# Two load queues and a new order of the work ahead of the first expert

### What does this kernel compute?

```
x = x + mlstm(layernorm(x), ctx, ctx)      # 4 heads of 32, sequences of 64 tokens
    ig, fg = gates of [q, k, v]; cums = cumsum(log_sigmoid(fg))
    log_D = cums_i - cums_j + ig_j, masked; D = exp(log_D - max_log_D)
    C = (q k^T / sqrt(32)) * D
    h = C / (max(|sum C|, exp(-max_log_D)) + 1e-6) v; per-head norm
x = x + ffn(layernorm(x))                  # 8 experts of 128 -> 256 -> 128, top 2 of 8
    moe_out = sum of weighted experts, then moe_out @ expm(gens[i]), i = 0..2
    mixed with a dense GELU branch by a sigmoid gate
```

### Which lines change?

SP's queue keeps the loads of the first tile, gets `el[1]` and `er[1]` from GpSimd's queue behind the decay rows of batch 0, and loses the seven other loads to ScalarE's queue, where they are issued ahead of ScalarE's first work. On ScalarE, `exp_transposed(1)`, `query_heads(1)` and two of the `weights_high` come later or between other steps. On VectorE the decay rows of the first batch go ahead of `query_norm(1)`, the series terms of groups 1 and 0 are spread over later places, and `norm_apply(0)` and `norm_low(0)` go ahead of `exp_join(0)` and `series_transposed` with `decayed(1)`. On TensorE `gates_t(0)`, the transposes, `exponents(0)`, `scores(1)`, `exp_join(0)` and `exp_turn` change places.

```diff
--- before.py
+++ after.py
@@ -365,6 +365,8 @@
             return bank[:, 0:NH * NB[i]]
 
 
+        x_tiles = x.rearrange("p (t c) d -> p t c d", c=C)
+
         block = stack.enter_context(nc.Block())
 
 
@@ -388,21 +390,18 @@
                 sp.wait_ge(s_res, t + 1)
                 sp.dma_start(out[:, C * t:C * t + C], res[:, t]).then_inc(s_out, 16)
 
-            x4 = x.rearrange("p (t c) d -> p t c d", c=C)
-            load_tiles(xs, x4, 0, s_x)
+            def fixed_rows(i):
+                n = slice(0, NB[0]) if i == 0 else slice(NB[0], N)
+                sp.dma_start(el[i][:, :, :], el_in[:, n]).then_inc(s_fixed[i], 16)
+                sp.dma_start(er[i][:, :, :, :], er_in[:, :, n]).then_inc(s_fixed[i], 16)
+
+            load_tiles(xs, x_tiles, 0, s_x)
             sp.dma_start(fst[:, :], first).then_inc(s_first, 16)
             load_tiles(cT, ctx_t, 0, s_c)
-            load_tiles(xs, x4, 1, s_x)
-            sp.dma_start(gmat[:, :, :, :], gens).then_inc(s_gens, 16)
-            load_tiles(cT, ctx_t, 1, s_c)
-            sp.dma_start(el[0][:, :, :], el_in[:, 0:NB[0]]).then_inc(s_fixed[0], 16)
-            sp.dma_start(er[0][:, :, :, :], er_in[:, :, 0:NB[0]]).then_inc(s_fixed[0], 16)
+            fixed_rows(0)
             load_tiles(vbd, ctx_v, 0, s_v)
-            sp.dma_start(w1f[:, :, :], w1).then_inc(s_w1, 16)
-            sp.dma_start(prm[:, :], params).then_inc(s_params, 16)
             decay_rows(0)
-            load_tiles(vbd, ctx_v, 1, s_v)
-            sp.dma_start(w2s[:, :, :], w2).then_inc(s_w2, 16)
+            fixed_rows(1)
             decay_rows(1)
             for t in range(TILES):
                 store(t)
@@ -494,8 +493,6 @@
             g.memset(xbd[:, TILES // 2:TILES], 0.0).then_inc(s_zeros, 1)
             query_rstd(0)
             scan_rows()
-            g.dma_start(el[1][:, :, :], el_in[:, NB[0]:N]).then_inc(s_fixed[1], 16)
-            g.dma_start(er[1][:, :, :, :], er_in[:, :, NB[0]:N]).then_inc(s_fixed[1], 16)
             query_rstd(1)
             for i in (1, 0):
                 series_start(i)
@@ -645,7 +642,18 @@
                 act.wait_ge(s_zs, t + 1)
                 a.activation(zt[:, :], zs[:, :], ACT.Tanh, bias=hgcb[:, 0:1], scale=0.5).then_inc(s_zt, 1)
 
+            def load_later_tiles(dest, src, done):
+                t0, t1 = BATCHES[1]
+                act.dma_start(dest[:, t0:t1], src[:, t0:t1]).then_inc(done[1], 16)
+
             a.preload_act_table_set("natural_log_exp_and_others")
+            load_later_tiles(xs, x_tiles, s_x)
+            act.dma_start(gmat[:, :, :, :], gens).then_inc(s_gens, 16)
+            load_later_tiles(cT, ctx_t, s_c)
+            act.dma_start(w1f[:, :, :], w1).then_inc(s_w1, 16)
+            act.dma_start(prm[:, :], params).then_inc(s_params, 16)
+            act.dma_start(w2s[:, :, :], w2).then_inc(s_w2, 16)
+            load_later_tiles(vbd, ctx_v, s_v)
             transposed(0)
             act.wait_ge(s_zeros, 2)
             query_heads(0)
@@ -654,19 +662,19 @@
             exp_transposed(0)
             transposed(1)
             exp_power(1)
-            exp_transposed(1)
-            least_normalizer(0)
             transposed(2)
             transposed(3)
-            query_heads(1)
+            least_normalizer(0)
             decay(0)
+            exp_transposed(1)
             weights_high(0)
             weights_high(1)
             log_sigmoid(1)
+            weights_high(2)
             head_squares(0)
+            weights_high(3)
             head_rstd(0)
-            weights_high(2)
-            weights_high(3)
+            query_heads(1)
             least_normalizer(1)
             norm_rstd(0)
             decay(1)
@@ -808,7 +816,7 @@
             def exp_join(i):
 
                 dve.wait_ge(s_exp_ps, NROT * (SERIES - 1 - i))
-                dve.wait_ge(s_poly_v, GROUP - 1 + 2 * (GROUPS - 1))
+                dve.wait_ge(s_poly_v, GROUP - 1 + 2 * (GROUPS - 1 - i))
                 scale = COEFF[GROUP * (i + 1)] / COEFF[GROUP * i]
                 v.scalar_tensor_tensor(out=tm[:, i], in0=product_u if i == 1 else product, scalar=scale, in1=poly[:, i],
                                        op0=ALU.mult, op1=ALU.add).then_inc(s_exp_t, 1)
@@ -1009,7 +1017,8 @@
             def first_tile():
 
                 yield from heads(0)
-                yield from pause(3)
+                series_term(0, 2)
+                yield from pause(2)
                 head_variance(0)
                 yield
                 exp_join(1)
@@ -1030,25 +1039,25 @@
             gate_weights()
             query_stats(1)
             gate_bias(0)
+            together(chain(running(0), decay_rows(0)))
             query_norm(1)
-            together(chain(running(0), decay_rows(0)))
             query_norm(2)
             query_norm(3)
             for k in range(1, GROUP):
                 series_term(2, k)
-            for i in (1, 0):
-                for k in range(2, GROUP):
-                    series_term(i, k)
             decayed(0)
             gate_bias(1)
+            for k in range(2, GROUP):
+                series_term(1, k)
             together(first_tile(), second_batch())
             norm_stats(0)
+            series_term(0, 3)
+            norm_apply(0)
             exp_join(0)
             half_gate_bias()
-            norm_apply(0)
+            norm_low(0)
             series_transposed()
             decayed(1)
-            norm_low(0)
             together(first_expert(0))
             exp_square(0)
             together(second_expert(0), heads(1))
@@ -1352,33 +1361,31 @@
             transposes(0)
             warm_up(1, 3)
             gates(0)
-            exp_powers(0)
             gates_t(0)
-            exp_powers(1)
-            exp_powers(2)
             scores(0)
+            each(exp_powers)
+            each(exp_powers_3)
             transposes(1)
-            each(exp_powers_3)
-            gates(1)
-            least_normalizer(0)
             transposes(2)
             transposes(3)
+            least_normalizer(0)
+            gates(1)
+            exponents(0)
             gates(2)
-            exponents(0)
             gates(3)
             values(0)
             gates_t(1)
             each(exp_join, 1)
+            warm_up(FILL, 2)
             scores(1)
-            warm_up(FILL, 2)
-            each(exp_join, 0)
             least_normalizer(1)
             warm_up(FILL, 2)
             exponents(1)
             norm_t(0)
-            each(exp_turn)
+            each(exp_join, 0)
             exponents(2)
             exponents(3)
+            each(exp_turn)
             logits(0)
 
             pe.wait_ge(s_exp_t, SERIES - 1)
```

### Where does the old version spend its time?

One profiled execution on the slowest core, in us unless ns is written; L12 is line 12 of the kernel. 1 busy time (PEld: TensorE's weight loads), 2 busy tenths in 40 slices (PEclk: granted clock), 3 DMA queues, 4 the chain that ended last, 5 costly groups with the idle time before them and its releaser, 6 DMA issues.

```text
span 118.5 us, 2494 instructions; the slowest of 8 cores (115.6 to 118.5 us)
## 1 busy us (share of the span) xinstructions
PE 106.4 (90%) x825; PEld 96.5 (81%) x825; DVE 74.9 (63%) x288; ACT 58.4 (49%) x147; POOL 47.7 (40%) x85
## 2 busy tenths in 40 slices
PE   6969980599996999999999999999999999999770
PEld 6958780497785998999999778999889999899740
DVE  5564984036997794791689773387985566604552
ACT  4065182052517969448766224656526657336220
POOL 7529930034095027478007676201959303400000
PEclk9996798555899999999998899999999999999995
DMA  3888999700000000000000000000010001000011
GB/s 79 199 244 228 287 265 340 306 36 3 4 4 0 6 0 3 0 6 3 0 0 3 6 0 0 0 0 0 7 43 0 0 0 44 11 0 0 6 44 44
DMA packets 2887, 6.58 MB, mean 56 GB/s; under 512 B 432, under 2 KB 1710, under 8 KB 2618
## 3 DMA queue, kind: packets, MB, share of 16 engines
q1 hardware_dynamic: 2682, 5.77, 16.3%
q0 software_dynamic: 192, 0.65, 1.7%
HBM read 5.86 MB, written 0.52 MB: 54 GB/s over the span
## 4 chain that ended last, share of the span: by engine, by line
PE 67%; DVE 14%; DMA 7%; issue 4%; POOL 3%; ACT 1%; SPq 1%; DVEq 0%; POOLq 0%
PE pb L1325 23%; PE pb L1315 7%; DMA er<-least 7%; PE pb L1317 6%; PE pb L1316 6%; PE pa L1188 4%; PE pa L1347 3%; PE pa L1345 2%; PE pa L1230 2%; PE pa L1174 2%; POOL rstd L421 2%; PE pa L1162 2%; PE pa L1295 2%; DVE xbd L1027 1%; PE pb L1162 1%
## 5 line engine op out<-in xcount | busy, mean ns | idle before, releaser
L631 ACT ACTIVATE hT<-pb,prm 128x256 f32<-128x256 f32 x64 | 26.9, 471 | 16.4 <-PE pb L1317 16.1
L1325 PE MATMUL pb<-w2s,hT 128*128 128x128 f32 x256 | 34.0, 277 | 0.0
L1325 PEld LDWEIGHTS pb<-w2s,hT 128*128 128x128 f32 x256 | 31.4, 193 | 0.2 <-ACT hT L631 0.2
L981 DVE SCALAR_TENSOR_TENSOR acc<-pb,wr,acc 128x128 f32<-128x128 f32 x56 | 17.2, 343 | 17.8 <-PE pb L1325 17.7
L1315 PE MATMUL pb<-xnh,w1l 128*128 128x256 f32 x64 | 20.8, 325 | 0.0
L1317 PE MATMUL pb<-xnh,w1h 128*128 128x256 f32 x64 | 18.1, 282 | 0.0
L1316 PE MATMUL pb<-xnl,w1h 128*128 128x256 f32 x64 | 18.0, 282 | 0.0
L1315 PEld LDWEIGHTS pb<-xnh,w1l 128*128 128x128 f32 x64 | 12.2, 191 | 1.1 <-issue 0.8
L1316 PEld LDWEIGHTS pb<-xnl,w1h 128*128 128x128 f32 x64 | 12.2, 191 | 0.0
L1317 PEld LDWEIGHTS pb<-xnh,w1h 128*128 128x128 f32 x64 | 12.1, 189 | 0.0
L476 POOL TENSOR_TENSOR w1l<-w1f,w1h 128x512 fp32r<-128x512 f32 x4 | 5.4, 1375 | 14.0 <-ACT w1h L592 14.0
(11 more groups left out here) (185 smaller groups left out, 213.3 us busy)
## 6 DMA issues: line engine op xcount, KB each, us to landing
w1f<-in_w SPq DMA_DIRECT2D x1, 1024.0 KB, 14.8
w2s<-in_w SPq DMA_DIRECT2D x1, 1024.0 KB, 10.7
vbd<-in_ctx_v SPq DMA_DIRECT2D x1, 792.0 KB, 8.9
out<-res SPq DMA_DIRECT2D x4, 128.0 KB, 1.7
er<-in_er_in POOLq DMA_DIRECT2D x1, 420.0 KB, 15.1
xs<-in_x SPq DMA_DIRECT2D x1, 384.0 KB, 4.7
gmat<-in_gens SPq DMA_DIRECT2D x1, 384.0 KB, 6.2
cT<-in_ctx_t SPq DMA_DIRECT2D x1, 384.0 KB, 7.4
```

What stands on the lines that cost most here:

```text
L631: a.activation(hT[:, e % 2, f, :], pb[:, f, 0:T], ACT.Gelu, bias=b1[:, HF * e + f:HF * e + f + 1]).then_inc(s_h, 1)
L981: ins = v.scalar_tensor_tensor(out=acc[:, par, c, :], in0=product, scalar=weight, in1=acc[:, par, c, :], op0=ALU.mult, op1=ALU.add)
L1325: ins = m.matmul(pb[:, 2 + e % 2, D * c:D * c + D], hT[:, e % 2, f, P * c:P * c + P], w2s[:, HF * e + f, :], start=(f == 0), stop=(f == HF ...
```

### How fast was the old version?

| | before |
|---|---|
| median time of 3 runs (lowest to highest) | 120.75 us (120.69 to 121.32) |
| span of the profiled execution, slowest core (all cores) | 118.5 us (115.6 to 118.5) |
| TensorE matmul busy | 106.4 us, 90% |
| VectorE, ScalarE, GpSimd busy | 74.9, 58.4, 47.7 us |
| DMA moved | 6.58 MB |
| a load of the first tile of x (128 KB), a store of a tile (128 KB), issue to landing | 2.3 us, 1.7 us |

### What was expected?

The prediction took the kernel ahead of the first expert to be bound by latency, in a chain of waits through the first tile's decay rows. Terms -5.0 - 0.5 - 1.0 + 2.6 = -3.9 us gave 116.9 us, range 114.3 to 119.4.

### Faster or slower?

The kernel now needs 7.4% more time.

The changed kernel takes 129.56 us (128.97 to 130.25, 4 runs) beside 120.72 us (120.53 to 121.32) before: a ratio of 1.074, 95% interval 1.0685 to 1.0795. It is slower by 8.8 us.

A forecast was written before the change was run, and what follows sets the result against it.

The forecast's parts named there:

- three terms: Ahead of the first expert: 5.0 us less for the decay-row copy, about 0.5 for tile 1's normalization, about 1.0 for clock.
- The bound of the stage: Ahead of the first expert: latency, not an engine's work, sets the time; an earlier start there reaches the end in full.
- The copy of the decay rows: First tile, ahead of the exponents: with bulk on another queue the last copy lands in 3 us, not 8.05; 5.0 less.
- this side: Strongest rival: bulk on ScalarE's queue delays small copies as before, new order adds 2.6 us; about 123.3 us; slower 0.09.
- The normalization of tile 1 behind the decay rows: Ahead of the exponents: 0.81 us leaves the chain; after what it covers of ScalarE's logarithm, about 0.5 us gained.
- The clock: First tile's exponents on TensorE: shorter idle time ahead gives a higher granted clock, about 1.0 us less.
- The new order's cost: End of the stage ahead of the first expert: about 0.9 us before norm_t(0) plus about 1.7 after it, 2.6 us more.
- The last part: Between norm_t(0) and the logits: exp_join(0), the copy behind exp_turn and decayed(1) now come there, about 1.7 us more.
- The hold of `norm_t(0)` by the later query heads: Query heads stand behind the head norm, so scores(1) and exponents(1) hold norm_t(0) back by about 0.9 us.

### Why was the prediction wrong?

The forecast was 116.9 us, faster by 3.9 us; the kernel is slower by 8.8 us. The main cause is the new order of the work between the first exponents and the first expert: with the order alone and the loads as before the kernel took 129.08 us (1.069), and with the load queues alone 121.95 us (1.009). So two steps of the forecast failed. The gains ahead of the first expert, 6.5 us in three terms, did not come: the exponents start 0.7 us later. And the cost of the order, put at 2.6 us, is 7.3.

**The bound of the stage: right.** The prediction said that the stage ahead of the first expert is bound by latency, and that what starts earlier or later there reaches the end in full. From the first expert to the end it is 78.6 us in every kernel run here.

**The copy of the decay rows, 5.0 us less expected: wrong.** The prediction had the last copy of the decay rows land 3 us after its issue instead of 8.05 once the bulk (1 MB of `w1f` and the other large loads) is on another queue, and left the time of its issue as it was. The landing did shorten: from the first copy's issue to the exponents it is 4.22 us instead of 7.96. The step that failed is the issue, a term put at nothing. The copies are issued only when the fixed rows of `el` and `er`, which are loaded, have landed, and their issue moved from 14.0 to 18.4 us, which took back more than the 3.7 us that the landing gave. Before, x, `fst` and `cT` of the first tile had no bulk ahead of them in the one queue, and the fixed rows, behind 1.2 MB of it, were there by 12.3 us. On a queue of their own all of them share the DMA engines with the bulk: the fixed rows landed at 16.6 us on the slowest core, and the 128 KB of x took 5.5 us instead of 2.3. The Trainium skill, "DMA: Bandwidth & Descriptors", section "Issuing engines are not separate DMA queues", says that DMAs of any issuing engine run on the same 16 DMA engines and interleave; the trace agrees, with these 5.5 us.

Nor does a queue without the bulk make the copy quick. With the bulk held on the second queue until the fixed rows had landed the last copy still took 7.53 us, though no bulk stood ahead of it on its own queue. With 2.4 MB of the loads held until the copies had landed the last one took 1.78 us, and the kernel 118.48 us. So traffic in flight on the other queue is enough to delay the copy. That its place in its own queue counts for nothing is not shown: in the changed kernel 264 KB of `vbd` still stand ahead of the copies on SP's queue, and on the slowest core they land at 21.1 us, behind the copies' issue. The prediction had named this side, that the shared DMA engines delay the copies as much as before, and the queues alone bear it out in the sum, 1.2 us slower, if by another way: the copies land sooner, but are issued later.

**The normalization of tile 1 behind the decay rows, 0.5 us less: not seen.** In the new order with the loads as before the copies are issued 0.5 us earlier (13.44 instead of 13.96 us), and the exponents still start at 22.20 us: from the issue to the exponents it is 8.62 us there instead of 7.96, so what the copies gained at the issue they lost again in flight.

**The clock, 1.0 us less by a shorter idle time of TensorE: absent where it counts.** On the slowest core the exponents take 2.08 us as before, at a granted clock of 0.50, behind 3.1 us of idle time (4.2 before). On four of the eight cores they take 1.11 to 1.13 us at 1.00, which before one core had, but the slowest core sets the time. The step was right in itself: with 2.4 MB held back TensorE is busy right up to the exponents on seven cores, its granted clock there is 1.00, and the stretch from the exponents to the first expert shrinks from 17.22 to 16.26 us.

**The new order's cost, 2.6 us: right in kind, far too small.** From the first exponents to the first expert it is 7.3 us (24.51 instead of 17.22, medians of the cores, as all stages here). The last part, put at 1.7 us, costs 2.2 (4.90 instead of 2.71). The hold of `norm_t(0)` by the later query heads, put at 0.9 us, was the mis-sized term: from the first values to `norm_t(0)` it is 15.45 instead of 10.91 us, 4.5 us more, and 1.0 us more lies ahead of the values. What was missed there:

- Two waits hold `norm_t(0)` side by side: `scores(1)` for the query heads, and `least_normalizer(1)` for the decay rows of batch 1, which VectorE now makes behind the first residual, since one step of pause fewer shifts two interleaved sequences. With the query heads alone put back the kernel stayed at 129.50 us; with these, the rows and the last part put back together it took 126.99. The rows alone were not put back, so that the two waits hold side by side rests on the traces: with the heads back, TensorE stood 3.0 us at `least_normalizer(1)` instead of 4.6 us at `scores(1)`.
- Behind such waits TensorE is granted half its clock for a while, and what stands ahead of `norm_t(0)` takes longer: the six fill products took about 1.6 us before and take about 2.6 us on the slowest core, and 2.9 us with the query heads put back. The fill that was meant to keep the clock up had slack before; now it stands on the chain. On the core that was profiled after (columns: stretch, its length, busy us and instructions, clock, DMA share, GB/s):

```profile
36.00:38.00 2.00, 0.00 (x0) 1.00 0.00 0
38.00:40.00 2.00, 0.49 (x5) 1.00 0.02 6
40.00:42.00 2.00, 2.00 (x17) 0.54 0.03 6
42.00:44.00 2.00, 2.00 (x12) 0.61 0.00 0
```

  TensorE did nothing for 4.6 us up to 39.5 us, and from 40 us on got 0.54 and 0.61.
- `gates(2)`, moved from TensorE's idle time ahead of the exponents to behind them, and the series terms, moved on VectorE from the wait for the exponents into the chain behind them, now stand on the chain. On TensorE the step from the exponents to the first values is 5.22 us instead of 3.60 where the granted clock is 0.50. With these two put back as well the kernel took 123.47 us.
- The split of the expert weights on GpSimd now runs beside the scan of batch 1, which took 0.41 us before and takes 1.47; before, it ran beside the residual, which took 1.38 us and now takes 0.42. So one instruction of this length stands on the chain in either kernel, and the cost is moved, not added.

Not settled is 0.9 us of the order's cost: with all that this list names put back (query heads, rows of batch 1, last part, `gates(2)`, series terms) the stretch takes 18.09 us, not 17.22. That the queues alone cost about 1 us is measured, but not which of their effects is how much of it; the exponents of the last core start 0.9 us later with them (23.6 instead of 22.7 us).

### What carries over to other kernels?

A second queue alone doesn't free a small transfer on the critical path: it still waits for what the DMA engines have in flight, and loads that were alone at the head of one queue get slower as soon as a second queue is busy. So ask not only when the transfer lands but also what must land before it is issued. What helped here is to issue bulk that is needed late only after the small transfer has landed; with the old order of the work that turned a loss into a gain of 2.1%. And work that stands in the shadow of a long wait is free only there: before moving it, list for the next product on the path every wait that ends ahead of it, with the fill and clock that come with them, since undoing the one that a trace shows last may give nothing.

### What did the runs show of the hardware?

- A copy of 2 KB within a core's memory took 1.78 us with the DMA engines idle, and 7.53 us with the bulk of another queue in flight. In that second run the copies were issued from 17.1 us on, and the first packet of SP's queue is in the trace at 22.4 us; in between ScalarE's queue moved 1.4 MB.
- A queue with small loads gets slower beside a queue with large ones: the fixed rows of the first tile (210 KB in two loads) landed at 16.6 us with the two queues, on the slowest core, and with one queue they were there by 12.3 us, when the first copy was issued, though 1.2 MB stood ahead of them.
- Three products of 128 columns by 128 (six records in the trace) took 0.67 us at a granted clock of 1.00 (2.4 GHz) and 1.58 us at 0.50 (1.2 GHz), behind a wait in which TensorE had done nothing.
